# The output projection of a gated convolution stage, from plain fp32 matmuls to split, rounded ones

### What is the reference?

```python
# x: (4, 48, 256, 256) float32, HID = 96, patches of 8 x 8
h = jnp.einsum('bchw,oc->bohw', _gn(x), w_in)           # 48 -> 192 channels
h = depthwise_conv_3x3(h, w_dw)
x1, x2 = jnp.split(h, 2, axis=1)
h = jax.nn.gelu(x1, approximate=False) * x2             # 96 channels
y = jnp.einsum('bchw,oc->bohw', h, w_out)               # 96 -> 48 channels
y = irfft2(rfft2(patches_8x8(y)) * fft_w)
x = x + y
```

### What was edited?

The weights are split once into `w_high` and `w_low`. Each strip's `hid_a` and `hid_c` are rounded by ScalarE into high parts, and GpSimd subtracts to get the low parts. The low part of `hid_c` lies in partitions 0 to 63 of `c_both`, under the high part in 64 to 127, with the weights laid out to match, so five rounded matmuls take the place of two fp32 ones in each of a strip's eight groups. The projection and the move of a strip come after the second half of the next strip, no longer after the first.

```diff
+        w_high, w_low = ph.sb("w_high", [128, 2, NC], F32R), ph.sb("w_low", [128, 2, NC], F32R)
+        a_high, a_low, c_both = ([ph.sb(f"{n}{k}", [128, G, 128], F32R) for k in range(2)] for n in ("a_high", "a_low", "c_both"))
...
         def _(pool):
             rs.pool_clear(pool)
-            with pool.Fori(0, B) as b:
-                rs.pool_batch(pool, b, quiet=gated)
+            def lows(strip):
+                if strip < 0:
+                    return
+                k = strip % 2
+                pool.wait_ge(split, strip + 1)
+                nc.gpsimd.tensor_tensor(a_low[k][:, :, :], hid_a[k][:, :, :], a_high[k][:, :, :], ALU.subtract).then_inc(a_split, 1)
+                pool.wait_ge(a_split, strip + 1)
+                pool.wait_ge(rs.rest, AHEAD + min(strip + 3, NSTRIP * B))
+                nc.gpsimd.tensor_tensor(c_both[k][0:64], hid_c[k][64:128], c_both[k][64:128], ALU.subtract).then_inc(split_rest, 1)
+                pool.wait_ge(split_rest, strip + 1)
+
+            for b in range(B):
+                rs.pool_batch(pool, b, quiet=gated, between=lambda strip: lows(strip - 2))
+            for strip in (NSTRIP * B - 2, NSTRIP * B - 1):
+                lows(strip)
...
             def project(b, s):
-                pe.wait_ge(gated, 4 + NH * b + 2 * s + 2)
+                pe.wait_ge(split_rest, NSTRIP * b + s + 1)
                 for j in range(2):
                     pe.wait_ge(moved, 2 * NSTRIP * b + 2 * s + j + 1)
                     for g in range(4):
                         o = px_sum[j][:, g * NC:(g + 1) * NC]
-                        nc.tensor.matmul(o, hid_a[s % 2][:, 4 * j + g, :], w_out[:, 0, :], start=True, stop=False)
-                        mm = nc.tensor.matmul(o, hid_c[s % 2][:, 4 * j + g, :], w_out[:, 1, :], start=False, stop=True)
+                        at = 4 * j + g
+                        terms = ((a_high, w_high, 0), (a_high, w_low, 0), (a_low, w_high, 0), (c_both, w_high, 1), (c_both, w_low, 1))
+                        for i, (x, w, half) in enumerate(terms):
+                            mm = nc.tensor.matmul(o, x[s % 2][:, at, :], w[:, half, :], start=(i == 0), stop=(i == len(terms) - 1))
                     mm.then_inc(projected, 1)
...
-                    if j == 0 and u:
+                    if j == 1 and u:
                         project(b, u - 1)
                 project(b, NSTRIP - 1)
...
         def _(act):
...
+                    if h % 2 == 1:
+                        u, k = h // 2, h // 2 % 2
+                        act.wait_ge(gated, 4 + NH * b + h + 1)
+                        act.wait_ge(projected, 2 * NSTRIP * b + 2 * u + 2)
+                        nc.scalar.copy(a_high[k][:, :, :], hid_a[k][:, :, :])
+                        nc.scalar.copy(c_both[k][64:128], hid_c[k][64:128]).then_inc(split, 1)
...
         def _(dve):
-            for k in range(2):
-                nc.vector.memset(hid_c[k][0:64, :, :], 0.0).then_inc(zeroed, 1)
+            dve.wait_ge(w_in, 16)
+            nc.vector.tensor_copy(w_high[:, :, :], w_out[:, :, :]).then_inc(w_split, 1)
+            dve.wait_ge(w_split, 1)
+            nc.vector.tensor_tensor(w_low[:, :, :], w_out[:, :, :], w_high[:, :, :], ALU.subtract).then_inc(w_split, 1)
+            dve.wait_ge(w_split, 2)
+            nc.vector.memset(w_low[0:64, 1, :].bitcast(F32), 0.0).then_inc(w_split, 1)
...
-                    if j == 0 and u:
+                    if j == 1 and u:
                         move(b, u - 1)
                 move(b, NSTRIP - 1)
...
-    w_out[64:128, 1] = w[128:192]
+    w_out[0:64, 1] = w_out[64:128, 1] = w[128:192]
```

More of the change, by code:

```diff
@@ L919, in pool_clear, with pool_batch @@
             pool.sem_inc(s, AHEAD)
-    def pool_batch(self, pool, b, quiet=None):
+    def pool_batch(self, pool, b, quiet=None, between=None):
         g = self.nc.gpsimd
@@ L946, in pool_batch @@
                             self.full["high"][u % self.slots][0:C2, :, :], ALU.subtract).then_inc(self.rest, 1)
+            if between:
+                between(NSTRIP * b + u)
     def wait_conved(self, eng, b, g):
@@ L1705, in gated_phase @@
         w_out = ph.sb("w_out", [128, 2, NC])
+        w_high, w_low = ph.sb("w_high", [128, 2, NC], F32R), ph.sb("w_low", [128, 2, NC], F32R)
+        a_high, a_low, c_both = ([ph.sb(f"{n}{k}", [128, G, 128], F32R) for k in range(2)] for n in ("a_high", "a_low", "c_both"))
+        w_split, split, split_rest, a_split = (ph.sem(n) for n in ("w_split", "split", "split_rest", "a_split"))
         stage = [ph.sb(f"stage{k}", [128, NC, G * QS]) for k in range(2)]
@@ L1708, in gated_phase @@
         projected, moved = ph.sem("projected"), ph.sem("moved")
-        w_in, zeroed = ph.sem("w_in"), ph.sem("zeroed")
+        w_in = ph.sem("w_in")
         stored = [ph.sem(f"stored{k}") for k in range(2)]
@@ L1751, in project @@
                         o = px_sum[j][:, g * NC:(g + 1) * NC]
-                        nc.tensor.matmul(o, hid_a[s % 2][:, 4 * j + g, :], w_out[:, 0, :], start=True, stop=False)
-                        mm = nc.tensor.matmul(o, hid_c[s % 2][:, 4 * j + g, :], w_out[:, 1, :], start=False, stop=True)
+                        at = 4 * j + g
+                        terms = ((a_high, w_high, 0), (a_high, w_low, 0), (a_low, w_high, 0), (c_both, w_high, 1), (c_both, w_low, 1))
+                        for i, (x, w, half) in enumerate(terms):
+                            mm = nc.tensor.matmul(o, x[s % 2][:, at, :], w[:, half, :], start=(i == 0), stop=(i == len(terms) - 1))
                     mm.then_inc(projected, 1)
-            pe.wait_ge(w_in, 16)
-            pe.wait_ge(zeroed, 2)
+            pe.wait_ge(w_split, 3)
             with pe.Fori(0, B) as b:
```

### What did one profiled run look like?

How to read it: one execution, slowest core, us unless ns; L and a number is a source line. 1 busy time by engine, 2 the same in 40 slices (tenths; PEclk the granted TensorE clock), 3 DMA queues, 4 the chain that set the end, 5 groups by cost and what they waited for, 6 DMA issues and landing times. The chain is left out here.

```text
span 10551.2 us, 203361 instructions
## 1 busy us (share of the span) xinstructions
PE 9711.7 (92%) x68980; PEld 8844.2 (84%) x68980; DVE 7259.6 (69%) x17379; ACT 3152.6 (30%) x3443; POOL 4681.7 (44%) x4447
## 2 busy tenths in 40 slices
PE   5889868887999989999799989999959999999989
PEld 4778855555999989988799989988859999999954
DVE  5555323334888868788688868766668888988854
ACT  1222223332225500244224520066623333333310
POOL 2333223333555545555455545544435554554510
PEclk9999879998999999999899999988879999999999
DMA  5443259997545566697774565589868787887879
GB/s 164 139 141 120 69 114 214 217 216 163 181 129 179 167 170 187 155 216 182 153 171 141 170 172 172 156 214 233 216 114 135 130 132 127 137 134 130 132 248 364
DMA packets 1537305, 1767.80 MB, mean 168 GB/s; under 512 B 839738, under 2 KB 1430912, under 8 KB 1468544
## 3 DMA queue, kind: packets, MB, share of 16 engines
q1 hardware_dynamic: 1536736, 1760.68, 68.9%
HBM read 845.92 MB, written 578.81 MB: 135 GB/s over the span
## 5 line engine op out<-in xcount | busy, mean ns | idle before, releaser
L262 PE MATMUL du_sum<-du_high,sw_down_high 96*96 96x256 f32 x6132 | 1081.9, 285 | 65.2 <-DVE du_high L324 37.2
L729 POOL TENSOR_TENSOR rl_wide<-rl_wide,rl_state 96x512 f32<-96x512 f32 x510 | 820.4, 1609 | 720.7 <-ACT rl_state L643 720.7
L262 PE MATMUL du_sum<-du_low,sw_down_high 96*96 96x256 f32 x6132 | 1116.8, 291 | 0.2
L262 PE MATMUL du_sum<-du_high,sw_down_low 96*96 96x256 f32 x6132 | 1074.6, 283 | 0.0
L1769 PE MATMUL gf_four<-gf_full_high,l_w_hid_full_high 128*128 128x256 f32 x3072 | 883.3, 288 | 47.0 <-DMA gf_left<-gf_full_high 44.8
L262 PEld LDWEIGHTS du_sum<-du_high,sw_down_high 96*96 96x96 f32 x6132 | 828.7, 164 | 72.8 <-DVE du_high L324 39.1
L1769 PE MATMUL gf_four<-gf_full_low,l_w_hid_full_high 128*128 128x256 f32 x3072 | 868.9, 283 | 5.3 <-DMA gf_left<-gf_full_low 4.6
L1769 PE MATMUL gf_four<-gf_full_high,l_w_hid_full_low 128*128 128x256 f32 x3072 | 872.0, 284 | 0.0
L1769 PE MATMUL gf_four<-gf_left,l_w_hid_left_twice 128*128 128x256 f32 x3072 | 870.0, 283 | 0.0
L1769 PE MATMUL gf_four<-gf_left,l_w_hid_left_low 128*128 128x256 f32 x3072 | 868.5, 283 | 0.0
L945 POOL TENSOR_TENSOR gf_full_low<-gf_sums,gf_full_high 96x2080 fp32r<-96x2080 f32 x128 | 595.8, 4654 | 610.9 <-DVE gf_hid_a L1853 605.9
(11 more groups left out here) (232 smaller groups left out, 25192.7 us busy)
## 6 DMA issues: line engine op xcount, KB each, us to landing
co_raw<-in_x_chunks SPq DMA_DIRECT2D x64, 1728.0 KB, 7.1
up<-du_wide SPq DMA_DIRECT2D x128, 768.0 KB, 12.4
down<-du_lines SPq DMA_DIRECT2D x28, 3072.0 KB, 21.3
right<-rl_lines SPq DMA_DIRECT2D x28, 3072.0 KB, 17.4
rl_wide<-up SPq DMA_DIRECT2D x64, 1024.0 KB, 10.5
du_lines<-down SPq DMA_DIRECT2D x28, 2048.0 KB, 8.9
rl_lines<-right SPq DMA_DIRECT2D x28, 2048.0 KB, 9.0
gf_left<-gf_full_high SPq DMA_DIRECT2D x128, 389.8 KB, 5.5
```

The lines of the kernel that those rows point to most:

```text
L262: mm = self.nc.tensor.matmul(self.half_line(r, c), w[0:kk, k, :], x[0:kk, (r - 1) % RING, 2 * c:2 * c + 2, k:k + PAIRS], start=(n == 0 and ...
L729: nc.gpsimd.tensor_tensor(at, at, by_sub_block(row), ALU.add).then_inc(placed, 1)
```

### How fast was the old version?

| | before |
|---|---|
| time, median of 3 | 10551.93 us (10533.55 to 10554.81) |
| the profiled execution, its time and span | 10552.95 us, span 10551.2 us |
| busy over the whole span | PE 92%, PEld 84%, DVE 69%, ACT 30%, POOL 44% |
| 8500 to 9000 us (gated phase), busy of 500 us | PE 495.15, PEld 494.38, DVE 441.20, ACT 159.45, POOL 255.27 |
| granted TensorE clock in that stretch | 0.99 of full speed |

### What did the forecast say?

The prediction took TensorE to bound the gated stage: 10552 us before, plus 114 us for 40 rounded passes a strip and 20 us for waits at batch ends, gave 10686 us, range 10630 to 10820.

### Did it help?

Change in run time: +3.2%.

| | before | changed |
|---|---|---|
| time, median | 10542.74 us (10523.09 to 10554.81, 4 runs) | 10875.11 us (10856.46 to 10904.78, 4 runs) |
| ratio | | 1.032, 95% interval 1.0289 to 1.0351 |
| the profiled execution's span | 10551.2 us | 10903.0 us |

The account below looks back on a forecast made before the run.

Parts of the forecast that it names:

- its own base of 10552: Whole kernel before the change: the 10552 us to which the prediction added 114 and 20 us.
- What bounds the phase: Gated stage: TensorE is the limit, so what a strip's projection costs it goes straight to the end.
- The pass of 96 columns: A strip's projection: load-bound rounded passes of 0.11 us, 40 taking 4.4 us against 3.5, adding 114 us over 128 strips.
- The two other possibilities that the prediction named: Rounded pass: 0.05 us with hidden load, about 10480 us (faster: 0.10); or 0.16 us at fp32's rate, about 10960 us.
- ScalarE's two copies and GpSimd's two subtractions lie beside this: A strip's projection: this work runs beside TensorE, each subtraction 2.3 us, with no term of its own in the sum.
- The wait at batch ends: Ends of the four batches: TensorE's wait for low part and subtractions grows from 4.1 to some 9 us, 20 in all.

### Why was the prediction wrong in size?

**The measured outcome.** The changed kernel took 10875 us against 10543 us, 332 us more, where 134 more than its own base of 10552 had been forecast. The main cause is TensorE's clock: over the gated phase it was at half its full level for 467 us, where it had been for 34, mostly in stretches of 3.4 us at the end of a projection of 40 rounded passes, which cost an estimated 175 us (worked out below). With the same passes parted in two pieces of 20 (GpSimd's second subtraction left out in both kernels) these stretches went away inside the batches and the time fell from 10846 to 10690 us, 156 us. The second cause is the rounded passes themselves, 0.9 us a strip, some 114 us over 128 strips. The third is the longer wait at the ends of the batches, 22 us.

**What bounds the phase: right.** The prediction took TensorE for the limit and added to the end what it was given. The changed kernel has TensorE busy 499.75 of 500 us inside a batch.

**The pass of 96 columns: right in size.** The prediction took 0.11 us for a rounded pass of 96 columns, because loading weights of 128 columns takes about 108 ns (189 against 162 ns for loads of 128 and 96 columns) however little streams behind them. Measured: 0.11 us, 40 passes in 4.40 us where 32 fp32 passes took 3.49 us. That the load sets this time is inferred from the two durations; no run changed the width of a pass. A strip inside the full clock took 18.90 us after and 18.03 us before. The Trainium skill ("TensorE: Matmul & The Clock Gate", "LDWEIGHTS (loading the stationary operand)") gives a load in ns as the number of columns over 1.2, by which an estimate for 128 columns is 107 ns; the trace agrees with its 0.11 us at the full clock. At the lower clock the same passes start 0.21 us apart (9140.70 and 9140.91 us), so there the page's figure does not hold and the measured one decides. The two other possibilities that the prediction named, 0.05 us a pass if the load hides and 0.16 us if a rounded pass ran like fp32 at four cycles a column, are both ruled out; the terms given for the second add up to some 10943 us rather than the 10960 stated.

**The clock: the step that failed.** The prediction does not speak of the clock: its sum priced every pass at the full clock, as if the granted clock stayed at the 0.99 it had, and so put this term at nothing without a reason. The clock became 0.92 and 0.91. Inside the batches TensorE was not idle, so no wait gave it away: behind a projection at full clock (9082.4 to 9086.8 us, 1.00) came 3.4 us at 0.51, in which wide matmuls started 0.21 us apart instead of 0.12. A strip took 20.4 us where it would have taken 18.9. With fp32 matmuls put back into the changed kernel the clock was 0.98 to 1.00, with the rounded passes parted it was 0.98 to 0.99, and with only GpSimd's subtraction left out it stayed at 0.90 to 0.92. So it is the row of 40 rounded passes that brings the clock down, and not the other engines' work.

What it is about such a row shows in part. With one of the five products left out, a row is 32 rounded passes and lasts 3.5 us, as 32 fp32 passes do; the clock fell at the end of 17 of 120 such rows, and of none of 120 with fp32 passes in the same place. With 40 rounded passes it fell at the end of 93 of 120. So both the kind of pass and their number count; why a rounded pass counts otherwise than one of the two passes of an fp32 matmul, at the same 0.11 us, no run here shows. Of 240 pieces of 20 with TensorE always busy beside them none brought the fall; with GpSimd's second subtraction kept 21 of 240 did, each together with 0.46 to 0.84 us in which TensorE waited, in 20 of the 21 for VectorE.

**"ScalarE's two copies and GpSimd's two subtractions lie beside this": half right.** The copies and the first subtraction nearly do: with fp32 matmuls and these two kept, the kernel took 10568 us against 10542, and of the 25 us 15 are longer waits at the batch ends (31.4 against 16.6 us). GpSimd's second subtraction does not. It reaches into the time when VectorE multiplies the first half of a strip, two SBUF operands, and the multiply then lasts until the subtraction ends: 1.83 us instead of 0.42. In the kernel before, GpSimd's work starts only behind a signal that VectorE gives when its multiplies are done, and they last 0.42 us. With fp32 matmuls this alone was 185 us (10753 against 10568 us). In the changed kernel at most 29 us of it show (10875 against 10846; the gated phase of the profiled executions is the same, 2658.4 and 2658.7 us), since TensorE is slower still. The costs do not add: a strip is set by the slower of TensorE (18.9 us, or 20.4 with the clock down) and VectorE (19.35 us when held).

**The wait at batch ends: right in size, incomplete.** Forecast were some 20 us more for the four ends, for the low parts of the last strip. TensorE's waits for them came to 38.8 us against 16.6 before, 22 us more. But the stretch at half clock at such an end also grew: at each of the three ends inside the phase it is 23.9 us long where it was 6.8, with TensorE at work in 13 to 14 us of it where it was in 5 to 7. That is a part of the 467 us above.

**The sum again.** A wide matmul takes 0.213 us at half clock and 0.120 at full, so a busy microsecond at half clock loses an estimated 0.44 us. In the gated phase of the changed kernel TensorE was busy for 425 us at half clock (467 less 42 idle), before for 27 (34 less 7); the 398 us between lose 175. With 114 for the passes and 22 for the waits this makes 311 us, and the phase of the profiled execution became 309 us longer. The other 43 of the 352 us between the profiled executions lie in the rest of the program, which the change does not touch and which took 8245 against 8202 us here and between 8171 and 8245 us over all the profiled kernels; they were not taken apart. For the kernel with parted passes and one subtraction, 114, 14 for the waits (31.0 against 16.6 us) and 12 for the clock (54 against 27 us at half clock and busy) make 140 us; its gated phase became 138 us longer, and its time 147 (10690 against 10542). The move of the projection to a later place costs nothing that shows: alone it gave 10541 us against 10544.

### What carries over to other kernels?

Price a narrow pass by its weight load too (here 0.11 us for 96 columns behind a load of 128), and then look at what a row of such passes does to the granted clock: a busy share of 100% does not show it, the granted clock and the distance of unchanged matmuls do (0.21 us instead of 0.12). Here it was better to put such passes among wide ones in two pieces than to issue them together, 10690 against 10846 us. Before giving GpSimd work that reads SBUF, find VectorE's instructions with two SBUF operands in the timeline, and keep the two apart; where VectorE was the limit, not doing so cost 185 us.

### What was unexpected of the hardware?

- TensorE's clock went to its lower level for 3.4 us at the end of 93 of 120 rows of 40 rounded passes, with no idle time before or after in the rows shown. The strips then ran 20.4 us apart (9041.57, 9061.99, 9082.44) instead of 18.9.
- With 32 rounded passes in a row it fell at the end of 17 of 120 rows, and with 32 fp32 passes of the same 0.11 us, in the same place, of none of 120. Two pieces of 20 rounded passes left it at 1.00 (9040 to 9140 us of that kernel).
- A narrow rounded pass, whose time at full clock is about that of its weight load, also slows with the clock: 0.11 us apart at 1.00, 0.21 us at 0.50.
- VectorE's `tensor_tensor` with both operands in SBUF ran from 0.42 to 2.57 us beside GpSimd; with an operand in PSUM it kept its 0.41 to 0.42 us.
